# The last second-layer step of a pair is placed between the turning of the normed rows and the router product

### What does this kernel compute?

```python
x = x + gat(layernorm(x))                      # attention over the edges, 8 heads
xf = layernorm(x)
idx = argmax(xf @ router_w.T + router_b)       # one of 32 experts for each node
h = relu(xf @ W1[idx] + b1[idx])               # 256 -> 64
x = x + relu(h @ W2[idx] + b2[idx])            # 64 -> 256
transformed = einsum('ni,rio->rno', layernorm(x), weight)   # 16 relations, 256 -> 256
...
```

### What does the change do?

In the pair's end, chunk 14 comes ahead of the last but one second-layer step, and the last second-layer step, which also adds the second layer's bias, comes behind `turn2` and ahead of `route`. The order before was: chunk 13, step 6, step 7, chunk 14, chunk 15, `turn2`, `route`. The order after is: chunk 13, chunk 14, step 6, chunk 15, `turn2`, step 7, `route`. No other engine's list changes.

```diff
-                for c in range(LATE_T, LATE_T + 1):
+                for c in range(LATE_T, LATE_T + 2):
                     chunk(g - 2, c)
                 outof(g, BANKS - 2)
-                outof(g, BANKS - 1)
-                for c in range(LATE_T + 1, 2 * CHUNKS_T):
+                for c in range(LATE_T + 2, 2 * CHUNKS_T):
                     chunk(g - 2, c)
                 turn2(g - 1)
+                outof(g, BANKS - 1)
                 route(g + 1)
```

### Where does the old version spend its time?

One profiled execution on the slowest core, in us unless ns is written; L12 is line 12 of the kernel. 1 busy time (PEld: TensorE's weight loads), 2 busy tenths in 40 slices (PEclk: granted clock), 3 DMA queues, 4 the chain that ended last, 5 costly groups with the idle time before them and its releaser, 6 DMA issues. The chain is left out here.

```text
span 3028.8 us, 39157 instructions
## 1 busy us (share of the span) xinstructions
PE 2529.5 (84%) x9508; PEld 1701.3 (56%) x9508; DVE 1785.2 (59%) x4152; ACT 906.6 (30%) x1799; POOL 1947.3 (64%) x1892
## 2 busy tenths in 40 slices
PE   4626999999999999998869953999999999940497
PEld 3515666666666666665546622666666666630265
DVE  6867665656566766666652016665556555444688
ACT  2312343334333433333223321333333333300321
POOL 6377746665667777787750027777777777776255
PEclk9858999999999999999989976999999999965699
DMA  7463545455545555555541265555556455443332
GB/s 247 115 191 93 149 143 150 137 157 151 152 141 165 163 157 156 164 171 153 153 123 70 82 218 183 152 156 156 150 155 184 143 147 150 142 121 99 123 123 69
DMA packets 257283, 443.01 MB, mean 146 GB/s; under 512 B 51178, under 2 KB 148066, under 8 KB 257186
## 3 DMA queue, kind: packets, MB, share of 16 engines
q0 software_dynamic: 84608, 232.41, 28.9%
q1 hardware_dynamic: 136626, 176.53, 16.9%
q10 hardware_dynamic: 35952, 33.04, 3.3%
HBM read 275.36 MB, written 166.45 MB: 146 GB/s over the span
## 5 line engine op out<-in xcount | busy, mean ns | idle before, releaser
L812 POOL DMA_INDIRECT gat_rows<-h_table,idx x799 | 902.9, 1130 | 374.9 <-issue 235.7
L1444 POOL DMA_INDIRECT rel_rows<-transformed,rel_idx x799 | 755.3, 945 | 468.0 <-issue 460.8
L1056 PE MATMUL bank<-tr_wr,tr_xt 128*128 128x512 f32 x1568 | 722.9, 601 | 51.1 <-ACT tr_row L905 46.2
L1056 PEld LDWEIGHTS bank<-tr_wr,tr_xt 128*128 128x128 f32 x1568 | 297.0, 192 | 334.0 <-issue 270.5
L905 ACT ACTIVATE tr_row<-bank 128x512 f32<-128x512 f32 x392 | 233.6, 597 | 661.5 <-PE bank L1056 636.2
L1499 PE MATMUL bank<-ex_xt,ex_w 128*128 128x512 f32 x896 | 420.2, 596 | 8.6 <-ACT ex_ht L1575 7.1
L1640 DVE SCALAR_TENSOR_TENSOR bank<-rel_rows,rel_now,bank 128x256 f32<-128x256 f32 x823 | 403.2, 490 | 40.3
L1021 PE MATMUL bank<-mo_xt,mo_w 128*128 128x256 f32 (+1 forms) x1600 | 408.9, 379 | 19.4 <-ACT mo_ht L896 17.7
L1508 PE MATMUL bank<-ex_w,ex_ht 128*128 128x256 f32 x1792 | 420.7, 380 | 0.0
L1508 PEld LDWEIGHTS bank<-ex_w,ex_ht 128*128 128x128 f32 x1792 | 341.6, 191 | 129.1 <-issue 93.6
L1039 PE MATMUL bank<-mo_w,mo_ht 128*128 128x256 f32 x1568 | 368.9, 381 | 5.3 <-ACT mo_ht L896 5.3
(11 more groups left out here) (296 smaller groups left out, 2252.4 us busy)
## 6 DMA issues: line engine op xcount, KB each, us to landing
transformed<-tr_row SPq DMA_DIRECT2D x392, 256.0 KB, 2.3
ys<-ex_y ACTq DMA_DIRECT2D x224, 128.0 KB, 2.0
gat_rows<-h_table,idx POOLq DMA_INDIRECT x799
rel_rows<-transformed,rel_idx POOLq DMA_INDIRECT x799
ex_w<-L_ffn_W SPq DMA_DIRECT2D x16, 512.0 KB, 12.1
ff_ye<-ys SPq DMA_DIRECT2D x14, 512.0 KB, 7.4
h_table<-hrow SPq DMA_DIRECT2D x49, 132.0 KB, 2.6
records<-xa SPq DMA_DIRECT2D x49, 132.0 KB
```

The source lines that it names most:

```text
L812: pool.indirect_dma_start(out=rows[:, column(u, j), :], out_offset=None, in_=p.h_table[:], in_offset=bass.IndirectOffsetOnAxis(ap=idx[u][: ...
L1056: ins = pe.matmul(p.bank[6 + c % 2][:], xt2[:, k, u * P:(u + 1) * P], wr[:, k, m * CW:(m + 1) * CW], start=(k == 0), stop=(k == KD - 1))
L1444: pool.indirect_dma_start(out=rows[:, column(u, j), :], out_offset=None, in_=p.transformed[:], in_offset=bass.IndirectOffsetOnAxis(ap=idx[ ...
```

### How long did it take before?

| | |
|---|---|
| time, median of 3 runs | 3033.62 us (3031.24 to 3037.5) |
| profiled execution: time, span | 3030.64 us, 3028.8 us |
| TensorE matmuls busy | 2529.5 us (84% of the span) |
| VectorE busy | 1785.2 us (59%) |
| ScalarE busy | 906.6 us (30%) |
| GpSimd busy | 1947.3 us (64%) |
| mean granted TensorE clock | 0.924 |

### What happened to the run time?

The kernel needs nearly the same time, 0.16% less.

The kernel with the change took 3031.02 us (median of 18 runs, 3024.57 to 3034.92) against 3036.17 us for the kernel before in the same comparison (18 runs, 3031.24 to 3040.21): a ratio of 0.9984 with a 95% interval of 0.9977 to 0.9991, about 5 us faster. The profiled execution has a span of 3022.7 us, 6.1 us less than before. Busy times hardly move: TensorE's matmuls 2530.5 us, VectorE 1783.8 us, ScalarE 906.6 us, GpSimd 1947.0 us. The granted TensorE clock is 0.922.

The account below looks back on a forecast made before the run. TensorE was taken to bound the kernel where the change acts. From 3033.6 us, a gain of 18 x 0.2 us for pairs plus 1 us for the last, about 4.6 us, gave 3029.0 us, range 3023 to 3034.5 us.

Parts of the forecast that it names:

- TensorE was taken to set the pace: Between 400 and 1600 us, TensorE's largest group waited only 47.8 us, 45.2 for ScalarE's evacuations; only removing empty TensorE time helps.
- The empty stretch: TensorE idle at a pair's end around ScalarE's copy of the turned rows: 0.13 to 0.29 us, almost wholly removed.
- The visible gap of 0.13 us: Between the router product's listed end at 915.65 us and the next pair's first product at 915.78 us.
- the part of 0.16 us ahead of that end: TensorE could have taken the next matmul about 0.16 us before the router product's listed end.
- The feared price: At a pair's end, part of the gain may return as weight loads no longer hidden by short turns and router products.
- 18 pairs with this gain: Of about 23 pairs, 18 were to gain 0.2 us each at their end.
- Some five pairs at the start without a gain: Some five of about 23 pairs, at the start, wait for ScalarE anyway and were left out of the gain.
- 1 us for the last pair: The last pair has no router product to cover its copy, so it was to gain 1 us.
- VectorE's later choice: VectorE's choice starts about 1 us later; it next waits until 921.63 us in any case, so this has room.
- the second layer end about 4 us later: The price of moving the last second-layer step behind the turning: its result comes about 4 us later to VectorE.
- The prediction's way to a slower end: VectorE's 1 us delay returns as a TensorE wait in each of 23 pairs: about 3052 us; chance of slower 0.07.

### Why was the prediction right, and where its sum was off?

**The main cause.** A pair is one round of the stage, two tiles of 128 nodes. At its end TensorE turns the normed rows, ScalarE copies them to SBUF, and the next pair's first relation product on TensorE needs that copy. From the start of the turning to that product it took 1.54 us before, and TensorE had only 1.24 us of work for that time: the turning itself, which takes 0.43 us up to the start of the next instruction, and a router product of 0.81 us. The remaining 0.30 us were empty. The last second-layer step of the experts, put behind the turning, fills them: the first relation product now starts 2.45 us after the copy has ended, against 0.15 us before, and a regular pair takes 59.66 us in place of 59.97 us. That step moved alone, with the relation product (chunk 14) left in its old place, gives the same 59.66 us and a ratio of 0.9979; moving chunk 14 alone gives 59.97 us and a ratio of 1.0. Taking the router product away from beside the copy makes the pair 60.75 us and the kernel 13.3 us slower, with the copy named as what the relation product waits for.

**TensorE was taken to set the pace: right for 16 pairs.** Its listed busy time between 315 and 1274 us is 957 of 959 us before and 959 of 959 us after, at a granted clock of 1.00, that is the 2.4 GHz level, in both. Nothing was to be had from the clock there.

**The empty stretch, estimated at 0.13 to 0.29 us a pair and taken as 0.2 us: mis-sized.** It was 0.30 us in a regular pair, just above the top of the estimate. The visible gap of 0.13 us counts from the modelled end of the last router matmul, and the part of 0.16 us ahead of that end was empty as well. The feared price, weight loads that short turns and router products no longer hide, does not show: from the start of the turning to the next instruction it is 0.43 us before (914.24 to 914.67 us) and after (909.33 to 909.76 us), and the router product takes 0.81 us up to the start of the relation product. The Trainium skill says in "Perfetto Trace Analysis", section "Tensor Engine Instruction (MATMUL, LD_WEIGHTS)", that the end of a matmul in a profile is estimated from the instruction's size and a delay, and not observed. This trace fits that: the listing has 2 us of idle time in 16 pairs that became 4.84 us shorter.

**18 pairs with this gain: the number was right.** The 16 regular pairs gave 4.84 us, and two more at the end of the stage 0.22 and 0.65 us; the latter has a router product for one tile only. Together that is 5.71 us, 0.32 us a pair on average.

**Some five pairs at the start without a gain, as they wait for ScalarE anyway: the place was wrong, and the rest is open.** The pairs in which TensorE waits for ScalarE to empty PSUM banks are the five between 1274 and 1633 us, late in the stage. They took 358.26 us before and 358.10 us after, where a regular gain would be 5 x 0.30 = 1.5 us. But over the profiles of all six kernels that stretch lies between 358.10 and 361.07 us, so that 1.5 us would not stand out. That another wait ends last there was argued from the list of waits (45.2 us for evacuations before and 46.7 us after, between 400 and 1600 us), and no run took that wait away.

**1 us for the last pair, which has no router product beside the copy: right.** There 1.03 us have gone, and with them a listed wait of 0.85 us for the copy.

**The sum.** 18 x 0.2 + 1 = 4.6 us was forecast, and the term that was too small is the 0.2 us. In the traces the gain is 4.84 + 0.16 + 1.98 = 7.0 us from the first regular pair to the next stage, and the spans differ by 6.1 us, since the time ahead of these pairs and the rest differ by 0.65 and 0.23 us the other way. The ratio over all runs gives 0.0016 x 3036.17 = about 4.9 us, and its interval 2.7 to 7.0 us. That 4.6 us came so near to 4.9 us is in part luck, since by the traces the term for the 18 pairs was a third too small. And of the 2.0 us between the forecast of 3029.0 us and the measured 3031.02 us, the time before accounts for more than the change: the forecast started from 3033.62 us, and the kernel before took 3036.17 us in the comparison.

**VectorE's later choice has room: right.** The prediction had the second layer end about 4 us later; VectorE takes its result 0.25 us ahead of the next pair's first relation product in place of 4.41 us, so 4.16 us later. Its choice of the expert, which needs the router's logits, starts 2.86 us after the router product's start in place of 1.13 us: 1.73 us later, where about 1 us was forecast. VectorE's next wait shrank from 4.05 to 2.02 us and took it up. The prediction's way to a slower end, about 3052 us if that delay lay on the path, did not come true; even 0.90 us more of it, with the step behind the router product, left the pair at 59.66 us.

### What carries over to other kernels?

Where an engine that sets the pace turns data, another one copies them, and the first needs the copy, put work that needs neither between the two; here the turning and the router product filled 1.24 us of a round trip of 1.54 us. Look for such stretches by start-to-start distances of an instruction that comes once a round: the idle time in the listing showed less than half of this one, and for the regular pairs the list of waits did not have it at all until it was laid bare. The Trainium skill, "Perfetto Trace Analysis", section "Optimization Strategy", says that the same gap again and again can mean too few buffers; here, by the traces, it was the time of a copy and its round trip, and the order of the work was enough.

### What did the runs show that was not expected?

A pair's length is the same to 0.01 us for 15 pairs in a row, so one profile tells 0.3 us a pair apart with ease, where the whole times of the runs spread over some 10 us. And the copy was hardly held up by ScalarE's own queue, though it looks so: before, ScalarE's evacuation of the last relation product of the pair ran from 914.55 us for 0.60 us, up to and into the copy, which started at 915.04 us, 0.80 us after the start of the turning. With the router product taken away from beside the copy, ScalarE stood idle for 0.66 us ahead of the copy, and the copy still started 0.76 us after the start of the turning (922.75 and 923.51 us). The queue thus cost some 0.04 us at most by these two traces, and a free ScalarE would not have closed the empty stretch of 0.30 us.
